# Nucleus selection in a graph network: the second step's mass evaluations, three on ScalarE and one on VectorE in place of two and two

## The diff under test

In the second step ScalarE makes three evaluations instead of two (`REACH[1]` has three entries) and VectorE one `finer_guess` instead of two; the constants move with them, so the dropped refinement (power 1.0, reach 9.1) is now ScalarE's third. VectorE's remaining call is the one behind `row_max`, `add_self`, `add_y` and `x1_stats`. The first step is as it was.

```diff
--- before.py
+++ after.py
@@ -46,10 +46,10 @@
 
 FIRST = ((0.264, 2.558, -2.683), (0.143, 2.265, -2.499))
 NEWTON = ((1.567, 0.0), (2.747, 0.218))
-MORE_POWER = 0.684
-FINE_POWER = (1.0, 0.418)
-REACH = ((8.9,), (10.1, 1.9))
-FINE_REACH = (9.1, 21.2)
+MORE_POWER = (0.0, 0.684, 1.0)
+FINE_POWER = 0.418
+REACH = ((8.9,), (10.1, 1.9, 9.1))
+FINE_REACH = 21.2
 LOW = 0.01
 DEPTH = (24, 48)
 SEGMENTS = (8, 16)
@@ -779,7 +779,7 @@
                 act.drain()
                 mix(g_step[:, :], g_step[:, :], -1.0, g_aim[:, :])
                 act.drain()
-                power = -MORE_POWER if i else -NEWTON[step][0] if step == 0 else g_power[:, :]
+                power = -MORE_POWER[i] if i else -NEWTON[step][0] if step == 0 else g_power[:, :]
                 nc.scalar.activation(g_log[1 - i % 2][:, :], g_step[:, :], ACT.Relu, scale=power,
                                      bias=g_log[i % 2][:, :])
                 act.drain()
@@ -990,25 +990,20 @@
                 V.tensor_scalar(f_cap[:, :], e_tops[par][:, 7:8], 1.0 + 2.0 ** -21, None, ALU.mult)
                 dve.drain()
 
-            def finer_guess(par, i):
-
-                point, power = guess[par], FINE_POWER[i]
-                most, least = 0.5 * (1.0 + power), 0.5 * (1.0 - power)
-                V.tensor_scalar(f_aim[:, :], point[:, :], FINE_REACH[i], f_goal[:, :], ALU.mult, ALU.add)
-                dve.drain()
-                if least:
-                    V.tensor_scalar(f_num[:, :], f_aim[:, :], most / least, f_all[:, :], ALU.mult, ALU.add)
+            def finer_guess(par):
+
+                point = guess[par]
+                most, least = 0.5 * (1.0 + FINE_POWER), 0.5 * (1.0 - FINE_POWER)
+                V.tensor_scalar(f_aim[:, :], point[:, :], FINE_REACH, f_goal[:, :], ALU.mult, ALU.add)
+                dve.drain()
+                V.tensor_scalar(f_num[:, :], f_aim[:, :], most / least, f_all[:, :], ALU.mult, ALU.add)
                 V.tensor_scalar(f_den[:, :], f_aim[:, :], least / most, f_all[:, :], ALU.mult, ALU.add)
                 mass_above(e_buf[par], point[:, :])
-                if least:
-                    V.tensor_tensor(f_num[:, :], f_num[:, :], mass[:, :], ALU.subtract)
+                V.tensor_tensor(f_num[:, :], f_num[:, :], mass[:, :], ALU.subtract)
                 V.tensor_tensor(f_den[:, :], f_den[:, :], mass[:, :], ALU.subtract)
                 dve.drain()
                 V.reciprocal(f_den[:, :], f_den[:, :])
-                if least:
-                    V.tensor_scalar(f_num[:, :], f_num[:, :], least / most, point[:, :], ALU.mult, ALU.mult)
-                else:
-                    V.tensor_tensor(f_num[:, :], f_aim[:, :], point[:, :], ALU.mult)
+                V.tensor_scalar(f_num[:, :], f_num[:, :], least / most, point[:, :], ALU.mult, ALU.mult)
                 dve.drain()
                 V.tensor_tensor(point[:, :], f_num[:, :], f_den[:, :], ALU.mult)
                 dve.drain()
@@ -1309,8 +1304,6 @@
                     if real(k):
                         dve.wait_ge(guess_ready, step * NT + k + 1)
                         targets(step, par)
-                        if step == 1:
-                            finer_guess(par, 0)
                     if real(k + 1) and not first(k):
                         row_max(step, k + 1, 1 - par)
                     if real(k - 1):
@@ -1321,7 +1314,7 @@
                         x1_stats(k - 3)
                     if real(k):
                         if step == 1:
-                            finer_guess(par, 1)
+                            finer_guess(par)
                         below_guess(step, k, par)
                         rank_candidates(step)
                         finish(step, k, par)
```

## The program it belongs to

```python
def adj_from_feats(Xa, W1, W2, W3):            # Xa: 3327 x 256
    logits = (Xa @ W1) @ W2 @ (Xa @ W3).T      # 3327 x 3327
    idx = argsort(-logits, axis=1)
    csum = cumsum(softmax(take_along_axis(logits, idx)), axis=1)
    k_i = sum(csum < 0.9, axis=1) + 1          # keep the largest, up to 90% of the mass
    keep = ranks_of(logits) < k_i[:, None]
    return softmax(where(keep, logits, -inf), axis=1)

# first layer, on h = relu(layernorm(x)), adj with unit diagonal added, as Rf (rows) and Rb (columns)
for s in range(2):                             # the two "steps"
    A = adj_from_feats(Xa, W1, W2, W3)
    Xf, Xb, Xa = Rf @ Xf, Rb @ Xb, A @ Xa
    Z = Z + Xf @ U1[s] + Xb @ U2[s] + Xa @ U3[s]
x = x + layernorm(h + Z) * gamma + beta
# second layer: attention over the edges, a graph convolution, two gates
x = x + gat_gcn(relu(layernorm(x)), adj, ...)
```

## Baseline

| | |
|---|---|
| median of 3 runs | 2860.47 us (2858.45 to 2863.25) |
| profiled execution: time, span | 2860.14 us, 2858.2 us |
| granted TensorE clock, mean | 0.978 |
| TensorE (PE) busy | 2701.9 us, 95% |
| VectorE (DVE) busy | 2185.6 us, 76% |
| ScalarE (ACT) busy | 1735.7 us, 61% |
| chain that ended last, by engine | PE 35%, DVE 35%, DVEq 15%, issue 10%, ACT 3% |

### Its profile

One profiled execution on the slowest core, in us unless ns is written; L12 is line 12 of the kernel. 1 busy time (PEld: TensorE's weight loads), 2 busy tenths in 40 slices (PEclk: granted clock), 3 DMA queues, 4 the chain that ended last, 5 costly groups with the idle time before them and its releaser, 6 DMA issues.

```text
span 2858.2 us, 41212 instructions
## 1 busy us (share of the span) xinstructions
PE 2701.9 (95%) x11968; PEld 1997.0 (70%) x11968; DVE 2185.6 (76%) x5101; ACT 1735.7 (61%) x3180; POOL 116.6 (4%) x170
## 2 busy tenths in 40 slices
PE   6699999999998499999999999999998999999997
PEld 4477777777785266666666666666666888888886
DVE  4678778778775888888988898889982477666773
ACT  4878878888874777777777777778743311111110
POOL 0000000000000001010011101010101000000000
PEclk9899999999998799999999999999999999999999
DMA  1121111111111011111011111111101022222220
GB/s 66 41 74 51 62 64 50 62 63 50 62 61 64 14 38 42 47 34 53 28 54 32 49 32 49 39 42 39 40 28 65 24 79 91 87 77 77 77 79 29
DMA packets 40599, 151.10 MB, mean 53 GB/s; under 512 B 5937, under 2 KB 19696, under 8 KB 40048
## 3 DMA queue, kind: packets, MB, share of 16 engines
q1 hardware_dynamic: 40432, 149.53, 15.2%
HBM read 142.70 MB, written 3.41 MB: 51 GB/s over the span
## 4 chain that ended last, share of the span: by engine, by line
PE 35%; DVE 35%; DVEq 15%; issue 10%; ACT 3%; DMA 1%; ACTq 1%; SPq 0%; POOL 0%; POOLq 0%
PE bank_l L664 10%; PE bank_t L659 10%; DVE cand L1032 6%; DVE a_buf L1023 6%; DVE tops L1267 5%; DVEq L979 5%; PE bank_s L530 5%; DVE a_buf L1099 4%; PE bank_xa L484 4%; DVEq L1234 2%; DVEq L1221 2%; DVE col_part L1242 1%; DVE ranked L1039 1%; DVEq L1244 1%; DVEq L1043 1%
## 5 line engine op out<-in xcount | busy, mean ns | idle before, releaser
L530 PE MATMUL bank_s<-fb,ring 128*128 128x512 f32 x1352 | 619.6, 594 | 0.0
L530 PEld LDWEIGHTS bank_s<-fb,ring 128*128 128x128 f32 x1352 | 252.4, 190 | 244.2 <-issue 234.7
L484 PE MATMUL bank_xa<-xs,tr 128*128 128x256 f32 x1352 | 325.6, 382 | 10.1 <-ACT tr L677 10.1
L530 PE MATMUL bank_s<-xs,ring 128*128 128x257 f32 x1352 | 330.0, 379 | 0.8 <-DMA ring<-in_adj_t 0.8
L484 PE MATMUL bank_xa<-xa,tr 128*128 128x256 f32 x1352 | 321.0, 379 | 0.0
L484 PEld LDWEIGHTS bank_xa<-xa,tr 128*128 128x128 f32 x1352 | 251.9, 189 | 86.3 <-issue 59.8
L659 PE MATMUL bank_t<-fb,e 128*128 128x258 f32 x1352 | 299.0, 380 | 1.3 <-ACT fb L677 1.3
L664 PE MATMUL bank_l<-xa,kq 128*128 128x257 f32 x1352 | 297.9, 379 | 2.1 <-DVE kq L1371 2.1
L914 ACT ACTIVATE a_buf<-a_buf 128x3328 f32<-128x3328 f32 x26 | 77.4, 2977 | 356.0 <-DVE a_buf L1364 356.0
L484 PEld LDWEIGHTS bank_xa<-xs,tr 128*128 128x128 f32 x1352 | 248.1, 189 | 59.4 <-ACT tr L677 28.5
L659 PEld LDWEIGHTS bank_t<-fb,e 128*128 128x128 f32 x1352 | 255.8, 189 | 40.2 <-issue 1.5
(11 more groups left out here) (217 smaller groups left out, 3910.4 us busy)
## 6 DMA issues: line engine op xcount, KB each, us to landing
ring<-in_adj_t SPq DMA_DIRECT2D x104, 832.0 KB, 4.6
e<-in_adj_t SPq DMA_DIRECT2D x52, 832.0 KB, 5.8
fb<-in_x SPq DMA_DIRECT2D x2, 1664.0 KB, 8.4
q_st<-kq SPq DMA_DIRECT2D x104, 32.0 KB, 3.1
kq<-in_x SPq DMA_DIRECT2D x26, 128.0 KB, 4.3
out<-stage SPq DMA_DIRECT2D x25, 128.0 KB, 1.7
kq<-in_u_all SPq DMA_DIRECT2D x1, 1536.0 KB, 6.6
ring<-in_rows SPq DMA_DIRECT2D x1, 384.0 KB, 3.6
```

What stands on the lines that cost most here:

```text
L484: last = mm(o, t[:, b * P:(b + 1) * P], other, start=start, stop=stop)
L530: last = mm(bank_s[:, 0:width], ring[:, half, b * P:(b + 1) * P], src[:, j * row:j * row + width], start=(j == 0), stop=(j == NT - 1))
```

## Timing with the edit

New time over old: 1.0654, so slower.

The changed kernel takes 3046.64 us (median; 3043.90 to 3048.59) against 2859.82 us of the kernel before measured beside it: 1.0654 times as long, 95% interval 1.0641 to 1.0667, 187 us more. The span of the profiled execution is 3042.0 us.

A forecast was written before the change was run, and what follows sets the result against it. TensorE, full at 47 us a tile, would give way to a TensorE-ScalarE ring of 53.3 us: 151 us over 24 steady tiles, about 8 for the first, a few at ScalarE's loop end, 160 in all; 3020 us, range 2975 to 3048.

The forecast's parts named there:

- The saved pass on VectorE: Second step's loop: one mass evaluation off VectorE, near 4.9 us a tile, worth nothing by itself as TensorE stays full.
- The ring of TensorE and ScalarE: Second step: mutual waits between logits, product and guess make a tile 34.0 + 8.2 + 9.0 + 2.1 = 53.3 us, against 47.
- TensorE's term: Second step, from the second logits to the copy of the product: TensorE works 34.0 us.
- ScalarE's loop end: End of ScalarE's loop, hidden so far: claimed to add a few us to the total.
- The 8 us for the first tiles: First tiles of the second step, where the extra guess is exposed: about 8 us more.
- The way to a faster kernel: TensorE overlaps the longer guess with work after the product, ScalarE's idle time takes the round: about 2850 us; chance 0.04 faster.
- its 24 tiles: Steady tiles of the second step: TensorE idles over 6 us in each, 151 us together.
- ScalarE's part: Second step, behind the copy of the product: 8.2 us to the norm's end plus 9.0 us for the added round.
- the tile before: One tile of the second step ahead of the change: taken as 47 us, with TensorE full.
- the 9 us put outside these tiles: First tiles, about 8 us, and the end of ScalarE's loop, a few more: they bring 151 us to 160 in all.

## Review

### Why the slowdown was forecast rightly, and what was mis-sized

The main cause: ScalarE's third evaluation was placed where ScalarE is on a ring with TensorE, and VectorE's saved pass was placed where VectorE only waits. TensorE may not start the second half of the next tile's logits before ScalarE has copied the first half; ScalarE, in program order, copies them only after its guess, and gets through its guess only after it has copied TensorE's product. A tile of the second step went from about 47.2 to 54.6 us. From the first to the last start of the second logits, 23 tiles, the changed kernel takes 1252.6 us (980.18 to 2232.74) and the kernel before 1084.7 us (976.95 to 2061.62): 168 of the 184 us between the two profiled executions.

- **The saved pass on VectorE brings nothing here: right.** It was argued that TensorE was busy 46.86 of 47.00 us of a tile, so 4.9 us less on VectorE could bring only TensorE's short waits in every other tile. With VectorE's part of the change alone, the exact search left out and the cut fixed so that the coarser guess can't steer the time, the kernel took 2848.5 us, 11 us less than before, TensorE still at 46.86 us; those waits, some 10 us together, were gone. And with the pass put back into the changed kernel as unused work it took 3049.4 us against 3046.6: VectorE had 6.7 us of waiting right behind that place. VectorE, which was called full beside TensorE, was not: it was busy 42.71 of 47.00 us.
- **The ring of TensorE and ScalarE sets the new tile: right.** It was forecast as 34.0 us of TensorE, 8.2 + 9.0 us of ScalarE and 2.1 us of copies. Measured were 35.6, 17.0 and 2.1 us. The proof that it is a ring and not plain lack of time on ScalarE: with one Relu pass of 3.3 us moved ahead of the copy of the product, into a wait of 3.9 us, the kernel took 2960.9 us, 86 us less for the same work.
- **TensorE's term was mis-sized by 1.6 us a tile.** It was taken from a tile ahead of which TensorE had not paused and in which its granted clock was 1.00, its upper level of 2.4 GHz. In the changed kernel TensorE stands idle 6.2 us in each tile, and over the 5.0 us behind that the mean granted clock is 0.60, so most of them ran at the lower level of 1.2 GHz. The Trainium skill, "TensorE: Matmul & The Clock Gate", section "HAM oscillation — how this bites in real kernels", describes this: idle gaps in a dense kernel bring the clock back to the half rate. This trace agrees, in every steady tile. With the Relu pass moved, idle times of only 2.9 to 3.1 us, shorter than the gaps that the section warns of, brought it down too in 20 of 21 tiles; there the measurement decides. With the 6.2 us filled by matmuls that nothing uses the clock stayed at 1.00, TensorE's part was 33.7 us, as in the kernel before in a tile that followed a short wait (1590.36 to 1624.07), and the kernel took 3001.9 us, 45 us less than the changed kernel. So of the 187 us some 45 are the clock's, as a consequence of the ring's idle time.
- **ScalarE's loop end, put at a few us, did not show.** Successive tiles start their second logits 54.6 us apart, and no wait stands between ScalarE's norm and its next copies.
- **The 8 us for the first tiles stood at the wrong end.** The first steady tile starts its second logits only 3.2 us later than before (980.18 against 976.95 us). The exposed evaluation shows in the last tile: behind the last start of the second logits ScalarE's guess comes after 50.7 us (2232.74 to 2283.48) and before the change after 40.1 us (2061.62 to 2101.72), 10.6 us more.
- **The way to a faster kernel did not open.** It needed TensorE to fill ScalarE's longer guess with its own work behind the product. It has some 13 us of that, and the guess, norm and copies now take 19.

The forecast of 3020 us thus fell short by 27 us. At 53.3 against 47 us a tile its 24 tiles came to 151 us; at the measured 54.64 against 47.2 us they come to 178. The missing clock cost is more than the whole of that, 24 x 1.6 = 38 us; ScalarE's part, 0.2 us shorter than its term, and the tile before, 0.2 us longer than was taken, give some 11 us back. That the 9 us put outside these tiles agree with the 9 us that are left is luck, since they lie elsewhere than was argued.

### What to carry to other kernels

Before work is moved to the engine with the most idle time, split that idle time by what ends it. ScalarE had 11 us a tile; this is where the most of them lay in the kernel before, from 1200 to 2050 us, in 18 tiles:

```profile
ACT junk_act L726 <- DVE shifts L1269: 60.5, 18, 4.4
ACT e L677 <- DVE inv_kept L1235: 46.7, 18, 3.8
...
ACT stage L677 <- PE bank_xa L484: 28.1, 18, 3.2
```

That is 3.4 us a tile in a wait for the maximum, 2.6 in one for the kept mass and 1.6 in one for the product. Added work can use such a wait only if it stands ahead of it in program order, as the moved Relu pass showed for the product. Write down the ring of waits across engines and sum it with the new work in it; if it exceeds the fullest engine's time, the difference is paid in every tile. And when a full TensorE is about to get an idle gap in every tile, count the slower matmuls behind the gap too.

### What the runs showed of the hardware

In the changed kernel the granted clock of TensorE fell in every steady tile, with an idle time of 6.2 us (mean 0.60 over the next 5.0 us). It fell during the idle time itself: it read 0.60 from 1629 to 1630 us and 0.50 from 1630 us on, before the matmuls of 1632.07 us. With the Relu pass moved the idle times were 2.9 to 3.1 us, and it fell in 20 of 21 tiles (in one of them a mean of 0.65 over the next 4.9 us); there it read 1.00 during the idle time and fell only once work had begun again. In the 21st, with an idle time of 2.93 us, it stayed at 1.00. So at this length the idle time alone does not tell whether the clock falls. It did not fall after idle times of 0.8 us with the filling matmuls (1.00 over the next 3.4 us), nor after one of 1.17 us in the kernel before (1.00 over the next 3.6 us). The Trainium skill, "TensorE: Matmul & The Clock Gate", section "Part 1: The HAM clock gate", names the half rate as the state that an idle array returns to; the low level seen here is consistent with it. That 24 wasted matmuls a tile made the changed kernel 45 us faster was the plainest sign that an idle TensorE has a price beyond its idle time.
